# Value products of a self-attention step in two lots of 256 queries, each behind a pair of scores

## What was changed

Except in the first and last step of a chunk, the value products of a step go in two lots of 256 queries: the first behind the third and fourth score of the next step, the second behind the first two scores of the step after that. The count `sa_pv_done` goes up behind the second lot. The products of a half's last step go behind the third and fourth score of the next half's first step (`begin_half`), where they went ahead of these. In the step that also turns the maxima, the second lot goes behind the turn.

```diff
+            def whole(s):
+                return s % TB in (0, TB - 1)
+
+            def weigh_part(half, b, s, part):
+                ch, kb = s // TB, s % TB
+                if part == 0:
+                    pe.wait_ge(sa_exp_done, half * STEPS * HG + (s + 1) * HG)
+                cols = slice(part * CH // 2, (part + 1) * CH // 2)
+                for j in range(HG):
+                    last = nc.tensor.matmul(ps[32 * j:32 * j + 32, 3, cols], v_grp[:, b, kb, j, :],
+                                            probs[:, (s % 2) * HG + j, cols], start=False, stop=False)
+                if part == 1:
+                    last.then_inc(sa_pv_done, 1)
...
+            def begin_half(half, b, ahead):
+                for i in range(2):
+                    score(half, b, 0, 2 + i)
+                    if ahead >= 2:
+                        if i == 0:
+                            begin_tile(half + 1, LEAD)
+                        tile_chunk(LEAD, i)
...
                 for s in range(STEPS):
                     for k in range(2):
-                        if k == 1 and s > 0:
-                            weigh(half, b, s - 1)
+                        if (s, k) == (0, 0):
+                            continue
...
+                        if s > 0 and whole(s - 1):
+                            if k == 0:
+                                weigh(half, b, s - 1)
+                        elif s > 0 and (k == 0 or s != TURN_STEP):
+                            weigh_part(half, b, s - 1, k)
                     if s == TURN_STEP and ahead >= 1:
                         pe.wait_ge(sa_exp_done, half * STEPS * HG + TURN_SLOT - 2)
                         turn_maxima(half + 1)
+                    if s == TURN_STEP:
+                        weigh_part(half, b, s - 1, 1)
...
+                if following is not None:
+                    begin_half(half + 1, following[1], ahead)
                 weigh(half, b, STEPS - 1)
...
+            begin_half(0, 0, 2)
             with pe.Fori(0, NG - 1) as g:
```

## The program it belongs to

```python
scores = jnp.einsum('bqhd,bkhd->bhqk', Q, K) / np.sqrt(DH)
attn = jax.nn.softmax(scores, axis=-1)
out = jnp.einsum('bhqk,bkhd->bqhd', attn, V).reshape(Bq, Lq, D)
```

## Where the time went without the edit

| | before |
|---|---|
| time, median of 3 runs (us) | 830.23 (827.48 to 833.33) |
| the profiled execution's own time / its span (us) | 827.82 / 826.2 |
| TensorE busy | 741.9 us (90%) |
| VectorE busy | 608.4 us (74%) |
| ScalarE busy | 421.8 us (51%) |
| row maxima (L1474), 256 on VectorE | 302.2 us, 1219 ns each |
| exponentials (L1704), 512 on ScalarE | 265.6 us, 606 ns each; 133.0 us idle before them, 79.7 of it ended by scores (L896) |
| scores (L896) on TensorE | 195.4 us busy, 23.4 us idle before them |
| value products (L910) on TensorE | 141.8 us busy |

### One profiled run, no edit

One profiled execution on the slowest core, in us unless ns is written; L12 is line 12 of the kernel. 1 busy time (PEld: TensorE's weight loads), 2 busy tenths in 40 slices (PEclk: granted clock), 3 DMA queues, 4 the chain that ended last, 5 costly groups with the idle time before them and its releaser, 6 DMA issues.

```text
span 826.2 us, 12637 instructions
## 1 busy us (share of the span) xinstructions
PE 741.9 (90%) x4382; PEld 425.3 (51%) x4382; DVE 608.4 (74%) x847; ACT 421.8 (51%) x753; POOL 149.2 (18%) x144
## 2 busy tenths in 40 slices
PE   4889999888999999999999999988886999998987
PEld 4866656773343333333333333323445777686667
DVE  7849897758988989898898868823237767697653
ACT  1234334330047878777777867775641543514521
POOL 6433210224430000000000005001101405004020
PEclk9879999995569999999999979997897999999989
DMA  8400002258551332415150505010211000000000
GB/s 262 147 1 1 2 1 85 77 190 229 111 129 52 96 86 77 104 57 118 36 135 28 136 29 129 15 68 2 74 60 53 1 1 27 1 2 26 2 25 27
DMA packets 25439, 55.73 MB, mean 67 GB/s; under 512 B 4114, under 2 KB 11460, under 8 KB 23860
## 3 DMA queue, kind: packets, MB, share of 16 engines
q1 hardware_dynamic: 22788, 47.62, 21.2%
q0 software_dynamic: 2608, 7.54, 2.9%
HBM read 27.42 MB, written 14.81 MB: 51 GB/s over the span
## 4 chain that ended last, share of the span: by engine, by line
PE 64%; DVE 15%; ACT 11%; issue 3%; DMA 3%; POOL 2%; SPq 1%; POOLq 0%; ACTq 0%; DVEq 0%
PE ps L896 16%; PE ps L910 16%; PE ps L641 11%; ACT probs L1704 8%; PE ps L695 6%; PE ps L876 4%; PE ps L1023 3%; DVE negmax_g L1474 3%; DVE negmax L1184 3%; PE ps L697 2%; DMA x_tok<-in_x_dram 2%; PE ps L672 2%; POOL xT L501 2%; DVE tmp L1212 2%; PE ps L706 2%
## 5 line engine op out<-in xcount | busy, mean ns | idle before, releaser
L1474 DVE TENSOR_REDUCE negmax_g<-ps 128x1 f32<-128x1024 f32 x256 | 302.2, 1219 | 47.3 <-PE ps L876 45.5
L1704 ACT ACTIVATE probs<-ps 128x512 f32<-128x512 f32 x512 | 265.6, 606 | 133.0 <-PE ps L896 79.7
L896 PE MATMUL ps<-qs,ks 50*128 50x512 f32 x510 | 195.4, 469 | 23.4 <-ACT probs L1704 18.1
L876 PE MATMUL ps<-ka,qa 48*128 48x512 f32 x448 | 184.8, 486 | 0.8 <-DVE negmax_g L1474 0.8
L896 PEld LDWEIGHTS ps<-qs,ks 50*128 50x128 f32 x510 | 85.6, 191 | 186.1 <-ACT probs L1704 152.8
L910 PE MATMUL ps<-probs,v_grp 128*32 128x512 f32 x1024 | 141.8, 627 | 0.0
L876 PEld LDWEIGHTS ps<-ka,qa 48*128 48x128 f32 x448 | 78.0, 194 | 12.4 <-DVE negmax_g L1474 5.8
L1212 DVE RECIPROCAL tmp<-ps 128x512 f32<-128x512 f32 x16 | 53.7, 3355 | 41.1 <-PE ps L709 41.1
L695 PE MATMUL ps<-qT,kbd 128*128 128x512 f32 x192 | 61.4, 446 | 1.5 <-ACT maxT L1611 1.4
L551 POOL DMA_DIRECT2D att_sums<-sums x16 | 8.8, 551 | 293.6 <-ACT sums L1711 293.6
L501 POOL TENSOR_TENSOR xT<-xh,xT 128x512 fp32r<-128x512 f32 x32 | 40.3, 1281 | 101.5 <-ACT xh L1589 93.0
(11 more groups left out here) (177 smaller groups left out, 830.7 us busy)
## 6 DMA issues: line engine op xcount, KB each, us to landing
qs<-qa SPq DMA_DIRECT2D x14, 384.0 KB, 6.4
ks<-ka SPq DMA_DIRECT2D x14, 384.0 KB, 7.3
q_parts<-parts SPq DMA_DIRECT2D x8, 512.0 KB, 3.7
k_parts<-parts SPq DMA_DIRECT2D x8, 512.0 KB, 4.9
att_sums<-sums POOLq DMA_DIRECT2D x16, 256.0 KB, 2.7
qa<-q_parts SPq DMA_DIRECT2D x28, 128.0 KB, 3.0
ka<-k_parts SPq DMA_DIRECT2D x28, 128.0 KB, 2.7
x_tok<-in_x_dram SPq DMA_DIRECT2D x4, 512.0 KB, 10.8
```

The lines of the kernel that those rows point to most:

```text
L876: mm = nc.tensor.matmul(ps[:, 4 + 2 * h + k, :], q_at[rows, slot, q * P:(q + 1) * P], k_at[rows, slot, k * CH:(k + 1) * CH], start=True, s ...
L896: nc.tensor.matmul(ps[:, score_bank(u), :], ks[b][rows, j // 2, kb * P:(kb + 1) * P], qs[b][rows, j // 2, ch * CH:(ch + 1) * CH], start=Tr ...
L1474: nc.vector.tensor_reduce(negmax_g[:, h * QT // 2 + at:h * QT // 2 + at + 1], ps[:, 4 + 2 * h:6 + 2 * h, :].rearrange("p a n -> p (a n)"), ...
L1704: nc.scalar.activation(probs[:, (s % 2) * HG + heads_of(half)[i], :], ps[:, score_bank(u), :], ACT.Exp, scale=SCALE).then_inc(sa_exp_done, 1)
```

## A guess before measuring

A loop between ScalarE and TensorE was taken to bound self-attention, with no engine full. 8 x 1.9 to 8 x 3.6 us plus 7 gave 22 to 36; 27 taken on 830 made 857 us, 8 in 10 between 842 and 872.

## On the chip

Change in run time: +9.3%.

The changed kernel took 906.57 us (median of 4 runs, 904.11 to 908.4) beside 831.78 us of the kernel before: 75 us more, at a ratio of 1.0929 with a 95% interval from 1.0889 to 1.0969. The profiled execution took 907.8 us, its span 906.1 us.

A forecast was written before the change was run, and what follows sets the result against it.

The forecast's parts named there:

- the loop: Self-attention, ScalarE and TensorE: a step grows from 2.6 us to 2.77 or 2.91, adding 1.9 to 3.6 us a half.
- The border: At a half's end: the copy of the sums waits 1.12 us, against 0.18; about 1 us more in seven halves.
- The other side that was named: Self-attention steps: if ScalarE could start late, 2.36 us a step, about 808 us; faster by over 1% had chance 0.06.

## Afterwards

### Why the prediction was wrong

**The main cause.** A step's first exponential waits until the probs buffer of two steps ago has been read, and the change had the second lot of products read it only behind the next step's first two scores. So both lots and two scores lie one behind the other in the loop between ScalarE and TensorE, and a step takes 3.10 us instead of 2.60. With a third buffer, waits relaxed to match and the order of TensorE left as the change has it, a step took 2.46 us and the time was 837 us instead of 907 (831 before), part of that by a higher clock. The direction and this mechanism were forecast; the size, 27 us of a measured 75, was not. Two terms of the sum failed: the loop was taken too short, and the clock was put at nothing.

**The loop was summed too short.** The forecast added up the links from exponential to exponential to 2.77 us for a step, or 2.91 if each lot, like the whole products, outlasted the start of the next score by 0.07 us; it was 3.10. Three terms were too small: a lot holds TensorE for 0.57 us and not half of 1.0; from the first of two scores to the next lot it is 0.66 and not 0.57; from the second lot to the exponential it is 0.79 and not 0.61 (or 0.68 with those 0.07 us). The rows that were added up had been read from another order. There the first and the third of three scores in a row started 0.57 us apart (423.92 and 424.49), and the third one's weights were loaded while the second ran:

```profile
424.26 0.39 PE L896 MATMUL ps<-qs,ks 50*128 50x512 f32 x1
...
424.26 0.18 PEld L896 LDWEIGHTS ps<-qs,ks 50*128 50x128 f32 x1
```

A lot's weights came 0.32 us behind the second score's start, where the third score had started 0.23 us behind it. And when the two lots follow one another, they hold TensorE for 1.00 us together, 0.14 less than two lots apart, so that price goes with the changes between scores and products and not with the split: with the products split but left in the old place, the kernel took 833.5 us. For 12 steps of a half the loop made 12 x 0.50 = 6.0 us, where 1.9 to 3.6 had been forecast. In the last half a part was hidden, as the forecast allowed: by the lots with the old border it grew from 57.4 to 59.8 us.

The Trainium skill, "TensorE: Matmul & The Clock Gate", section "Part 2: What happens when you issue a matmul", says that weights are pulled ahead of a running matmul when the row groups do not conflict, or when they go into a background buffer. The trace agrees with the first: the second score's weights of 50 rows are loaded at 348.91, while the first score, from 348.80 to 349.29, still runs; the products' weights, which fill all 128 rows, begin only with the products, at 349.46. No run here shows the second.

**The border was right.** The forecast was that the copy of the sums at a half's end would wait as in its middle and cost 1 us in each of seven halves. It waited 1.12 us instead of 0.18. With the lots in place a half was 1.2 us shorter with the old border, 8 us in seven halves; the moved border alone took the kernel from 831 to 836 us.

**The clock was left out of the sum.** All terms had been taken at the clock of 1.00, at which the steps of before ran but for their start, two short stretches and the last half. In the changed kernel the granted clock was 0.50 from 393 to 472 us, and a step there took 4.76 us: by these rows 79 x (1 - 3.10 / 4.76) = 28 us. The half with most of this stretch took 75.3 us, the half ahead of it 50.8. In the same way the kernel before lost 14 x (1 - 2.60 / 4.07) = 5 us in its two short stretches, so this one makes about 23 us of the difference. The lots alone, with the old border (871 us, about 39 more), and the border (5 to 8) leave 28 to 31 of the 75; the rest of it may lie in the last two halves, where the changed kernel was at half clock from 612 to 640 us and from 653 to 664, and the kernel before from 570 to 584. Without the added time at half clock it would have been 831 + 39 + 5 to 8, some 875 to 878 us, still above the forecast's upper end of 872.

It is shown that the low clock costs this; it is not shown what brings it about. The longer loop is not enough: with the old border the clock stayed at 1.00 for 320 us of steps of 3.09 us. The border's wait is not enough: alone it left the mean clock at 0.918 to 0.930. Nor did it help to fill TensorE's idle time in the step: with a score computed a second time there, the kernel ran at mean clocks of 0.776 to 0.915 and took 893 to 995 us. And the two parts are not both needed: of four executions with the lots alone, one had 0.872 and took 911.75 us.

The traces show a pattern. Both falls of the clock in the kernel before within its first seven halves (at 392 and 481 us) came about 3 us behind a copy of the sums in the middle of a half, for which TensorE had waited. In the first six halves of the three traces with both the lots and the moved border, all eight falls came 2 to 3 us behind the copy at a half's end: at 394 us in the changed kernel, at 338, 434 and 526 us with the third buffer, and at 342, 461, 530 and 594 us with the score computed twice. But most such copies were passed without a fall, and the changed kernel's next one, at 612 us, stood at no copy, though behind a wait of TensorE of 0.72 us. So the cause stays open.

**The other side that was named**, a step at the reductions' 2.36 us if only ScalarE could start late, needed a third buffer; with it TensorE's own 2.46 us was the limit.

So of 75 us the loop made about 39, the border 5 to 8, and the low clock about 30.

### What to carry to other kernels

Before work is split and spread over an in-order engine, look which of its parts carries the count that frees a buffer: moving the last part back moves the release back, and two buffers that were enough are then one too few. When a loop of waits is summed, take each link from rows in which the same two kinds of work follow one another; here four links at such a change came out 0.07 to 0.11 us longer than they had been added up. And give a forecast a tail for the clock: a program whose steps run at full clock can meet a long stretch at half of it.

### What the runs showed of the hardware that was not expected

In the changed kernel TensorE, busy for 76.43 of 79 us, stayed at half clock (1.2 GHz) for all of that stretch, while with the lots alone it was busy for 282.62 of 320 us and kept the full 2.4 GHz. With the third buffer it was busy for 24.00 of 24 us at a granted clock of 0.51. At the lower clock the same work fills more time, but these rows show that a busier TensorE was not a faster clocked one here. Sixteen products of 256 columns in one run took the same 1.00 us as eight of 512.
